# Splitting the expert weights: ahead of the routing, or between the first 32 scatters

**Profile.** One profiled execution on the slowest core, in us unless ns is written; L12 is line 12 of the kernel. 1 busy time (PEld: TensorE's weight loads), 2 busy tenths in 40 slices (PEclk: granted clock), 3 DMA queues, 4 the chain that ended last, 5 costly groups with the idle time before them and its releaser, 6 DMA issues.

```text
span 489.5 us, 6386 instructions
## 1 busy us (share of the span) xinstructions
PE 374.0 (76%) x1910; PEld 305.5 (62%) x1912; DVE 304.3 (62%) x602; ACT 253.8 (52%) x517; POOL 211.5 (43%) x245
## 2 busy tenths in 40 slices
PE   2886998799345553599998899989989458887593
PEld 1664885577224432488886889988978346655362
DVE  4976779998115411397986676676759147854263
ACT  5756665556305101477765455655666056554361
POOL 5447932157776777000001232333317754647230
PEclk9767999999766965599999799999999769999796
DMA  6995000001110211000201143343232222214011
GB/s 183 350 354 187 0 1 1 23 17 49 54 50 21 70 54 54 0 19 4 66 1 44 43 130 108 107 129 110 62 98 76 54 60 54 69 45 106 21 44 44
DMA packets 36874, 36.24 MB, mean 74 GB/s; under 512 B 3600, under 2 KB 28656, under 8 KB 36848
## 3 DMA queue, kind: packets, MB, share of 16 engines
q1 hardware_dynamic: 32752, 27.53, 18.2%
q0 software_dynamic: 4096, 8.40, 6.3%
HBM read 19.10 MB, written 16.78 MB: 73 GB/s over the span
## 4 chain that ended last, share of the span: by engine, by line
PE 49%; DVE 21%; another core or an unknown queue 13%; issue 8%; ACT 7%; SPq 1%; DMA 1%; POOL 1%; DVEq 0%; ACTq 0%
PE PS L457 13%; PE PS L459 12%; PE PS L458 12%; PE PS L511 6%; DVE mx L957 5%; DVE pl L942 4%; PE PS L556 2%; ACT ph L809 2%; ACT PS L800 1%; PE PS L659 1%; PE PS L667 1%; ACT xy L885 1%; DVE gu_sb L1185 1%; DVE pl L1115 1%
## 5 line engine op out<-in xcount | busy, mean ns | idle before, releaser
L800 ACT ACTIVATE PS<-PS 128x512 f32<-128x512 f32 x128 | 74.8, 584 | 142.7 <-PE PS L459 78.5
L942 DVE TENSOR_TENSOR pl<-PS,ph 128x512 fp32r<-128x512 f32 x128 | 87.6, 685 | 62.0 <-ACT ph L809 39.8
L957 DVE TENSOR_REDUCE mx<-PS 128x1 f32<-128x512 f32 x128 | 84.4, 682 | 60.8 <-remote 42.7
L809 ACT ACTIVATE ph<-PS 128x512 fp32r<-128x512 f32 x128 | 76.5, 598 | 12.1 <-ACT PS L800 0.4
L457 PE MATMUL PS<-gq,xT 128*128 128x512 f32 x128 | 56.4, 441 | 26.4 <-DVE pl L942 18.8
L511 PE MATMUL PS<-xT,gq 128*128 128x512 f32 x128 | 53.0, 454 | 29.7 <-DVE mx L957 26.7
L457 PE MATMUL PS<-ph,rows 128*128 128x512 f32 x128 | 55.8, 436 | 20.7 <-DVE pl L942 14.2
L418 POOL DMA_INDIRECT slots_x<-xn,posu x64 | 62.7, 980 | 19.8 <-issue 18.9
L458 PE MATMUL PS<-pl,rows 128*128 128x512 f32 x128 | 53.2, 416 | 0.0
L458 PE MATMUL PS<-gq,xT 128*128 128x512 f32 x128 | 53.1, 415 | 0.0
L459 PE MATMUL PS<-ph,rows 128*128 128x512 f32 x128 | 53.1, 415 | 0.0
(11 more groups left out here) (183 smaller groups left out, 757.4 us busy)
## 6 DMA issues: line engine op xcount, KB each, us to landing
slots_x<-xs SPq DMA_DIRECT2D x1, 5120.0 KB, 21.8
xy<-slots_x SPq DMA_DIRECT2D x20, 256.0 KB, 2.9
slots_y<-xy SPq DMA_DIRECT2D x20, 256.0 KB, 2.4
xn<-in_L_attn_x SPq DMA_DIRECT2D x8, 256.0 KB, 3.8
w_f<-in_L_ffn_Wgu SPq DMA_DIRECT2D x1, 2048.0 KB, 12.5
late<-in_L_ffn_Wgu SPq DMA_DIRECT2D x1, 2048.0 KB, 18.1
xs<-in_L_attn_x SPq DMA_DIRECT2D x8, 256.0 KB, 3.1
out_y<-made SPq DMA_DIRECT2D x8, 256.0 KB, 2.5
```

The lines of the kernel that those rows point to most:

```text
L800: A(S[:, n % 3], S[:, n % 3], ACT.Exp).then_inc(exp_done, 1)
L809: A(ph[:, i % RING], S[:, n % 3], ACT.Copy).then_inc(s_hi, 1)
L942: v.tensor_tensor(dst, S[:, n % 3], high.bitcast(F32), ALU.subtract).then_inc(s_lo, 1)
L957: v.tensor_reduce(mx4[:, a, c:c + 1], MX[:, n % 2], AX.X, ALU.max).then_inc(mx_free, 1)
```

**Timings so far.**

| | us |
|---|---|
| runs | 499.5, 503.44, 490.23 |
| median of the runs | 499.5 |
| the profiled execution, its own time | 491.29 |
| its span, first to last instruction | 489.5 |
| mean granted TensorE clock, share of full speed | 0.879 |
| busy: PE, DVE, ACT, POOL | 374.0, 304.3, 253.8, 211.5 |

**Task.**

```python
xn = layernorm(x)
s = xn @ W_spin.T + b_spin
energy = s @ W_J.T
affin = softmax(energy @ s.T / sqrt(128))          # 2048 x 2048 in each batch
attn = tanh(beta * (s + mean(s) @ W_global.T + affin @ s))
logits = xn @ Wg.T + bg                            # 16 experts
top2 -> rw = softmax(top_vals)
gu = xn @ Wgu[e] + bgu[e]; gate, up = gu[..., ::2], gu[..., 1::2]
gated = (clip(up) + 1) * min(gate, 7) * sigmoid(1.702 * min(gate, 7))
moe = sum over the two experts of rw * (gated @ Wd[e] + bd[e])
out = x + attn + moe
```

**Change tried.** The splitting leaves its place ahead of the routing. It is done one expert at a time, a cast and a subtraction of 128 by 384 elements, behind every second scatter of c = 0: 16 pieces for 32 scatters. Nothing else is moved, and PE waits for 16 increments of `w_lo` in place of 4.

```diff
-            pool.wait_ge(w_row, 16)
-            for k in range(4):
-                q = slice(k * NE // 4, (k + 1) * NE // 4)
-                g.tensor_copy(wh[:, q], w_f[:, q]).then_inc(w_hi, 1)
-                pool.wait_ge(w_hi, k + 1)
-                g.tensor_tensor(wl[:, q], w_f[:, q], wh[:, q].bitcast(F32), ALU.subtract).then_inc(w_lo, 1)
-
...
                 for t in range(NT):
                     pool.indirect_dma_start(slots_x, bass.IndirectOffsetOnAxis(ap=posu[:, c, t:t + 1], axis=0),
                                             xn[:, t], None).then_inc(scat[c], 16)
+                    if c == 0 and t % 2:
+                        k = t // 2
+                        if k == 0:
+                            pool.wait_ge(w_row, 16)
+                        g.tensor_copy(wh[:, k], w_f[:, k]).then_inc(w_hi, 1)
+                        pool.wait_ge(w_hi, k + 1)
+                        g.tensor_tensor(wl[:, k], w_f[:, k], wh[:, k].bitcast(F32), ALU.subtract).then_inc(w_lo, 1)
...
-            pe.wait_ge(w_lo, 4)
+            pe.wait_ge(w_lo, NE)
```

**Estimate beforehand.** PE's semaphore signals, late when POOL's indirect DMAs follow closely, were taken to stall all three engines; 491.29 less 27 gave 464, plus half of an 8 us run offset, 468; range 458 to 476 (0.62), 8 in 10 for 455 to 486.

**Outcome.**

| | before | after |
|---|---|---|
| median of ten runs, us | 497.85 (490.23 to 503.44) | 468.72 (466.56 to 474.76) |
| profiled execution, us | 491.29 | 468.18 |
| its span, us | 489.5 | 466.4 |
| mean granted TensorE clock | 0.879 | 0.920 |

The account below looks back on a forecast made before the run.

Parts of the forecast that it names:

- The old place is worth nothing: Splitting ahead of the routing, 43.70 to 63.7: removal gains nothing, as POOL idles 8.08 us until the first routing step.
- the sum: Steps 32 to 79: first round's late signals gone, second round at its old price; 25.7 or 28.1 us, taken as 27.
- What goes: First round of scatters: its late signals vanish; steps 32 to 38 take 10.9 us in place of 34.73.
- rival of no cure: First round: pauses too short to empty what fills, late signals last until 172; 505 us, slower; chance 0.08.
- rival that the scatters are not the cause: Something else on in 121 to 200 us delays PE's signals; spacing scatters buys nothing, 491 us; chance 0.08.
- The price on POOL: First round with splitting inside: 3.8 to 4.1 us a scatter pair, 21 to 26 us longer, taken as 22.
- The second round: Scatters from 173.9 to 214.3, late signals from 183.1 at step 68; step 79 at 232.8.
- The floor of the prediction: Second round costs less, POOL bounds: slots not before 221, step 79 about 223; gains 38, 453 us; chance 0.08.
- The count of seven: Scatter rounds and gathers: late signals begin after seven indirect DMAs in a row; a pause restarts the count.
- what fills: Something unnamed, filled by indirect DMAs 1.26 us apart, delaying PE's signals when full, emptied by POOL's pauses, even 0.84 us.
- the rival of a half cure: First round: each pause leaves a little behind, late signals return half way; 478 us, up to 486; chance 0.14.
- the half of 8 us: Whole kernel: profiled run lies 8 us under the median; half left in for run spread, giving 468 over 464.

Follow-up runs that it names:

- the lump: The move alone, on the kernel before: the splitting done as one lump of 20 us between the two rounds of scatters; 500.61 us, ratio 1.0107.
- the last experiment: The changed kernel with a short pause (one memset) behind every second scatter of c = 1 as well; 471.37 us, ratio 0.9420.
- the pauses alone: Kernel before, splitting left ahead of the routing, a dead tile overwritten three times behind every second scatter of c = 0; 472.1 us, ratio 0.9524.
- By fours: Kernel before with one memset on a dead tile behind every fourth scatter of both rounds; 478.16 us, ratio 0.9633.
- by threes: Kernel before with one memset behind every third scatter of both rounds and every second gather; 441.51 us, ratio 0.8805.
- by two: Kernel before with one memset behind every second scatter of both rounds, 448.87 us; behind every second gather too, 422.77 us.
- the kernel with half the bytes: Kernel before, each scatter writing 64 of the 128 columns, 256 bytes a row in place of 512; 492.35 us in its one run.

**Why the prediction was right, and where its steps were off.**

**The old place is worth nothing.** So it was: POOL then idles for 35 us before the first routing step, and the lump, which clears the same place, wins nothing. The first routing step even came 3.8 us later in the profiled execution, by chance and not by the change: the lump and the last experiment have the same list on POOL up to there, and their first routing step is at 70.92 and 70.87, where the changed kernel has 75.54 (last section). That is most of what separates 23.1 from the 27 of the sum.

**What goes.** The first round's late signals went wholly, as the sum had it, and for its reason: the pauses alone do the same, the move alone does nothing. The rival of no cure falls with it: no exponent is late before step 72. The rival that the scatters are not the cause falls with the lump, whose late signals move with the second round. The Trainium skill's rule that no DMA contends with a compute engine (SBUF — State Buffer, "Who interferes with whom") would have made the change worth nothing, read beyond the memory's ports; the runs disagree with that reading: by spacing POOL's DMAs alone the kernel went from 498.31 to 422.77 us.

**The price on POOL.** 4.12 us a pair against 3.8 to 4.1, a round 23 us longer to its last scatter against 22 (63.3 for 40.2). The row that was missing, from a subtraction to a scatter, is 0.16. POOL was done with `rows1` at 179.94 and step 66 came at 181.90: two us to spare, not six.

**The second round** began at 180.38, predicted 173.9, of which 3.8 are the late start. It cost 30 us in its steps, as in the sum (five steps in 38.8 us), and step 79 stood at 235.62 against 232.8. The first late step was 72 and not 68. The floor of the prediction, slots not before 221 and step 79 not before 223, stands too, as an estimate: where POOL's chain binds, step 79 comes 2.90 us behind the first slots (226.26 to 229.16), so the slots at 225.16 allow it at 228.1 in the changed kernel; less the late start that is 221.4 and 224.3. By this some 7.5 of the 30 us are paid, 235.62 less 228.1, and through the rest PE would wait for POOL in any case. Pacing the second round wins only 1.8 of them because it lengthens that round by 5.7 (45.3 us to its last scatter in place of 39.6). The time of 453 itself no run shows.

**The count of seven.** The onset was read nearly rightly: in the changed kernel the first late wait begins at 191.58 (193.32 less 1.74), when six scatters had gone out behind one of 1.37 us at 182.96. The step of the prediction that failed is the reading that any pause empties what fills, so that the count begins anew. By fours and by threes each pause leaves something over, as the rival of a half cure had it, and the late signals come at about the seventeenth and the twentieth scatter. The change was far enough on the safe side, 2.04 us from scatter to scatter over its first round (63.3 for 31), for this to change nothing.

**The size.** 27 us were taken off and 468 was forecast, against the median of 468.72. That it fits to a microsecond is partly luck. For the profiled execution the sum gives 464, and 468.18 came: the chance of the late start took 3.8, and the half of 8 us that was left in for the spread of the runs made up for it. And behind step 79 the same lists took from 228.6 to 242.7 us in the profiled executions of different kernels. The guess that the spread of the runs is in the late signals is borne out in part: the four runs with every DMA paced lie within 1.5 us of each other (422.26 to 423.78), seven of the kernel before on the same chip within 7.0 (495.61 to 502.62).

**Slips in the working that changed nothing.** In the eight slices read at the start the clock stood at 9 in two, the tenth and the fourteenth, not in one. In the second round of the kernel before six scatters, not seven, had gone out when the first late wait began. By its own terms the rival of no cure has PE at step 47, not 45, when the second round bites, and comes out some 4 us shorter.

What it is that fills, and why it holds back PE's semaphores alone, stays open. (ACT's came on time: from 118 to 205 us in the kernel before, no L942 of DVE starts over 0.04 us behind ACT's L809 and its own engine's last.) By these runs it isn't the bytes and it isn't POOL's arithmetic; descriptors, semaphore increments and the order of writes were not told apart.

**What to carry to other kernels.**

When several engines stand still at once and the profile can't name what ended the wait, set the late signals against the list of POOL's indirect DMAs; here, issued every 1.26 to 1.42 us for long, they delayed what PE signalled, by up to 17 us in the changed kernel and 21 in the one with the pauses alone; by two, at 1.47, not at all. Pace them, with work that has to be done anyway if it is off the chain, and with an idle 0.4 us behind every second one otherwise; then look at what the longer round now delays. A placement that wins may win for the gap that it makes, and the cheapest experiment is the gap without the work.

**What the runs showed of the hardware that I had not expected.**

A DVE instruction of 128 by 4 elements took 2.25 and 2.19 us in the changed kernel, where the longest of the eight took 0.79 before. It reads two tiles in SBUF while POOL subtracts in SBUF:

```profile
29.62 9.34 POOL L367 TENSOR_TENSOR w_f<-w_f,late 128x1024 f32<-128x1024 f32 x4 [10.86 <-DMA w_f<-in_L_ffn_Wd]
...
29.77 2.25 DVE L936 SCALAR_TENSOR_TENSOR shift<-mv,rstd 128x4 f32<-128x4 f32 x1
...
32.14 2.19 DVE L936 SCALAR_TENSOR_TENSOR shift<-mv,rstd 128x4 f32<-128x4 f32 x1
```

The weights had landed 1.0 us sooner than before (29.62 for 30.64), and DVE's first of these came 0.6 later (29.77 for 29.20), so POOL's first subtraction began 0.15 ahead of it and not behind. The four subtractions take 9.34, 2.3 each: DVE waited one of them out, twice, and everything up to the scatters came some 3.8 us later. That the two waits are all of the 3.8 is not shown: the kernel with half the bytes has one such wait, 2.31 us at 29.40, and its step 32 stands at 117.16, no later than before. The Trainium skill has this rule (SBUF — State Buffer, "Who interferes with whom"): a DVE instruction with two inputs in SBUF shares a port with GpSimd's reads, and the one that comes second waits for the whole of the other. The trace agrees.
